# A GNN layer on one core: edge pipeline one step deeper behind the running sums, update product ahead of the flips of h, node's last addition at the end of its step

## The edit

The edge groups' update is handled one step later: TensorE flips the sums of group s-5 at the head of its step, and makes the update product of s-5 ahead of the flips of h(s-1). ScalarE copies the flipped sums right after `ht`; its squares of the product take group s-6 and its relu s-8. VectorE norms and mixes group s-7, with the norm (gamma, beta) moved from the end of the step to behind the message's norm, and adds the relu's result for group s-9. The refills of the ring are spread over 36 groups instead of 40. The node step does its last addition for group s-6 at its end, instead of s-7 in its middle.

```diff
@@ -52,7 +52,7 @@
 RING = 32
 EARLY = 5
 AHEAD = 8
-REFILLED = 40
+REFILLED = 36
 EPS = 1e-5
 FAR = float(1 << 20)
 NO_NODE = 1 << 17
@@ -646,9 +646,6 @@
                     gain(dve, nd, g, 2)
                 if live(s.back(1), NG):
                     minus_mean(dve, nd, s.back(1), G)
-                f = s.back(7)
-                if live(f, NG):
-                    final(dve, nc.vector, nd, f, o[:, f.at % 4])
                 if new:
                     L.begin(dve, s)
                     L.mark(row_stats(L, s, xload[:, s.at % XS, 2:4], 2))
@@ -669,6 +666,9 @@
                         last = mix_row(g, k, hrow[:, g.at % 4], xload[:, g.at % XS], o[:, g.at % 4])
                     one_mark(nd["mix"], dve, g, last)
                     beta(dve, nd, g, t_buf[:, g.at % 4], be_upd)
+                f = s.back(6)
+                if live(f, NG):
+                    final(dve, nc.vector, nd, f, o[:, f.at % 4])
 
             def border_columns():
 
@@ -823,7 +823,7 @@
 
 
             def edge_step(s):
-                g, m = s.back(6), s.back(4)
+                g, m = s.back(7), s.back(4)
                 fin, new, summing = live(g, EG), live(s, EG), live(m, EG)
                 q = s.back(3)
                 if live(q, EG):
@@ -845,7 +845,7 @@
                     gain(dve, ed, g, 2)
                 if live(s.back(1), EG):
                     minus_mean(dve, ed, s.back(1), 2 * G, -0.5)
-                f = s.back(8)
+                f = s.back(9)
                 if live(f, EG):
                     final(dve, nc.vector, ed, f, o[:, f.at % 4])
                 q = s.back(3)
@@ -855,6 +855,14 @@
                     ed["rstd"].after(dve, s)
                     one_mark(ed["gamma_m"], dve, q, by_std(acc[:, q.at % 4], pm, s.at % 4, 2 * G, g_msg))
                     beta(dve, ed, q, acc[:, q.at % 4], be_msg, G, "beta_m", "gamma_m")
+                if fin:
+                    if beyond(g, 4):
+                        dve.wait_ge(s_scat[g.at % 4], g.rounds(16 * G))
+                    else:
+                        dve.wait_ge(s_st[g.at], 16 * len(range(g.at, NG, 4)))
+                    ed["rstd"].after(dve, s)
+                    one_mark(ed["gamma"], dve, g, by_std(t_buf[:, g.at % 4], py[:, g.at % 2], s.at % 4, 3 * G, g_upd))
+                    beta(dve, ed, g, t_buf[:, g.at % 4], be_upd)
                 if new:
                     L.begin(dve, s)
                     dve.wait_ge(s_gdst[s.at % 4], s.rounds(G * 16, G * 16))
@@ -867,10 +875,6 @@
                         acc[:, q.at % 4], acc[:, q.at % 4], 0.0, weights.unsqueeze(2).to_broadcast([P, G, H]),
                         ALU.max, ALU.mult))
                 if fin:
-                    if beyond(g, 4):
-                        dve.wait_ge(s_scat[g.at % 4], g.rounds(16 * G))
-                    else:
-                        dve.wait_ge(s_st[g.at], 16 * len(range(g.at, NG, 4)))
                     ed["gain"].after(dve, g)
                     fat = slot_base(dve, g)
                 if summing:
@@ -895,13 +899,8 @@
                 if new:
                     L.wait()
                     moment(L, s, 2 * G, 2)
-                if fin:
-                    ed["rstd"].after(dve, s)
-                    one_mark(ed["gamma"], dve, g, by_std(t_buf[:, g.at % 4], py[:, g.at % 2], s.at % 4, 3 * G, g_upd))
-                if fin:
-                    beta(dve, ed, g, t_buf[:, g.at % 4], be_upd)
-
-            run_steps(dve, node_step, NG, 7, 9, 8, first=4, beside=edge_step)
+
+            run_steps(dve, node_step, NG, 6, 9, 8, first=4, beside=edge_step)
 
             z = Group(0)
             tx, th = tail_x.unsqueeze(1), tail_h.unsqueeze(1)
@@ -920,7 +919,7 @@
                     one_mark(tl["nb"], dve, z, nc.vector.scalar_tensor_tensor(
                         tail_nb[:, :], tail_mv[:, 0, 0:1], -1.0, tail_rs[:, 0:1], ALU.mult, ALU.mult))
 
-            run_steps(dve, edge_step, EG, 8, 2 * EUN, EUN, first=7, beside=tail_step)
+            run_steps(dve, edge_step, EG, 9, 2 * EUN, EUN, first=6, beside=tail_step)
 
             tl["msg"].after(dve, z)
             dve.wait_ge(s_tf, 16)
@@ -983,8 +982,8 @@
             def edge_step(s):
                 if live(s.back(1), EG):
                     ed["stats"].after(act, s.back(1))
-                if live(s.back(6), EG):
-                    ed["post"].after(act, s.back(6))
+                if live(s.back(7), EG):
+                    ed["post"].after(act, s.back(7))
                 if live(s.back(3), EG):
                     ed["square_m"].after(act, s.back(3))
                 logs(act, ed, s, 4 * G, 1.0 / H)
@@ -995,10 +994,13 @@
                 rstds(act, ed, s, 4 * G)
                 if live(g, EG):
                     one_mark(ed["ht"], act, g, nc.scalar.activation(ht_dst[:, (g.at + NG) % 4, :], pt[:, 1, :], ACT.Copy))
-                if live(s.back(7), EG):
-                    gated_relu(act, ed, s.back(7))
-                if live(s.back(5), EG):
-                    post(act, ed, s.back(5), (s.at + 1) % 4, 3 * G, G, 1.0)
+                g = s.back(5)
+                if live(g, EG):
+                    evacuate(ed, g, at_[:, g.at % 2, :], pa[:, :], ACT.Copy, "at", "aflip")
+                if live(s.back(8), EG):
+                    gated_relu(act, ed, s.back(8))
+                if live(s.back(6), EG):
+                    post(act, ed, s.back(6), (s.at + 1) % 4, 3 * G, G, 1.0)
                 g = s.back(1)
                 if live(g, EG):
                     ed["nb"].after(act, g)
@@ -1008,9 +1010,6 @@
                     H_.mark(h_rows(g, hrow[:, (g.at + NG) % 4], slot(g, 0, at), 0))
                 if live(g, EG):
                     H_.mark(h_rows(g, h_dst[:, (g.at + NG) % XS], slot(g, 1, at), G))
-                g = s.back(4)
-                if live(g, EG):
-                    evacuate(ed, g, at_[:, g.at % 2, :], pa[:, :], ACT.Copy, "at", "aflip")
                 if live(s.back(2), EG):
                     ed["msg"].after(act, s.back(2))
                     one_mark(ed["square_m"], act, s.back(2), squares(pm, (s.at + 1) % 4, 2 * G, G, 1, 1.0))
@@ -1035,7 +1034,7 @@
                     one_mark(tl["h"], act, z, nc.scalar.activation(tail_h, tail_x, ACT.Relu, bias=tail_nb[:, :],
                                                                    scale=tail_rs[:, 0:1]))
 
-            run_steps(act, edge_step, EG, 7, 2 * EUN, EUN, first=6, beside=tail_step)
+            run_steps(act, edge_step, EG, 8, 2 * EUN, EUN, first=6, beside=tail_step)
 
             evacuate(tl, z, ht_dst[:, 0, 0:H], pt[:, 0, 0:H], ACT.Copy, "ht", "flip")
             evacuate(tl, z, at_[:, 1, 0:H], pa[:, 0:H], ACT.Copy, "at", "aflip")
@@ -1095,6 +1094,10 @@
                     one_mark(nd["upd"], pe, g, last)
 
             def edge_step(s):
+                g = s.back(5)
+                if live(g, EG):
+                    ed["sum"].after(pe, g)
+                    one_mark(ed["aflip"], pe, g, flip(pa[:, :], acc[:, g.at % 4]))
                 g = s.back(2)
                 if live(g, EG):
                     ed["ht"].after(pe, g)
@@ -1107,16 +1110,7 @@
                         last = nc.tensor.matmul(pm[:, k, :], ht_dst[:, (g.at + NG) % 4, k * H:(k + 1) * H], w_all[:, 1, :],
                                                 start=False, stop=k == G - 1)
                     one_mark(ed["msg"], pe, g, last)
-                g = s.back(4)
-                if live(g, EG):
-                    ed["sum"].after(pe, g)
-                    one_mark(ed["aflip"], pe, g, flip(pa[:, :], acc[:, g.at % 4]))
-                g = s.back(1)
-                if live(g, EG):
-                    ed["h"].after(pe, g)
-                    flip(pt[:, 0, :], hrow[:, (g.at + NG) % 4])
-                    one_mark(ed["flip"], pe, g, flip(pt[:, 1, :], h_dst[:, (g.at + NG) % XS]))
-                g = s.back(4)
+                g = s.back(5)
                 if live(g, EG):
                     if beyond(g, 2):
                         ed["gamma"].after(pe, g.back(2))
@@ -1131,13 +1125,18 @@
                         last = nc.tensor.matmul(py[:, g.at % 2, k, 0:H + 1], ht_dst[:, (g.at + NG) % 4, k * H:(k + 1) * H],
                                                 w_u1[:, :], start=False, stop=k % 2 == 1)
                     one_mark(ed["upd"], pe, g, last)
+                g = s.back(1)
+                if live(g, EG):
+                    ed["h"].after(pe, g)
+                    flip(pt[:, 0, :], hrow[:, (g.at + NG) % 4])
+                    one_mark(ed["flip"], pe, g, flip(pt[:, 1, :], h_dst[:, (g.at + NG) % XS]))
 
             node_step(Group(0))
             node_step(Group(1))
             pe.wait_ge(s_b3, 16)
             pe.wait_ge(s_prep, WEIGHTS)
             run_steps(pe, node_step, NG, 2, 9, 8, first=2, beside=edge_step)
-            run_steps(pe, edge_step, EG, 4, 2 * EUN, EUN, first=2)
+            run_steps(pe, edge_step, EG, 5, 2 * EUN, EUN, first=2)
 
 
             z = Group(0)
```

## What the kernel has to compute

```python
h = relu(layernorm(x))
em = relu(LN(concat(h[src], h[dst]) @ msg_w + msg_b) * msg_g + msg_beta) * edge_weight
msgs = segment_sum(em, dst); counts = segment_sum(1, dst)
messages = msgs / (counts + 1e-8)            # 0 where a node has no edge
gate = sigmoid(h @ gate_w + gate_b)
h_new = relu(LN(concat(h, messages) @ upd_w + upd_b) * upd_g + upd_beta)
out = x + gate * h_new + (1 - gate) * h
```

## Baseline

| | before |
|---|---|
| median of 3 runs | 1020.2 us (1019.88 to 1020.75) |
| the profiled execution's own time, its span | 1017.71 us, 1016.0 us |
| busy: VectorE, ScalarE, TensorE, GpSimd | 944.9, 874.6, 700.3, 681.8 us |
| VectorE busy in 60 to 450 us (nodes) | 389.24 of 390.00 us |
| VectorE busy in 500 to 560 us, granted clock | 47.59 of 60.00 us, 0.87 |
| VectorE busy in 560 to 750 us, granted clock | 181.15 of 190.00 us, 0.91 |
| VectorE's waits in 450 to 1016 us: `nb` (L379) for ScalarE's `rs` | 17.9 us in 37 waits, the longest 4.1 |
| the same: `work` (L441) for ScalarE's `rs` | 4.6 us in 2 waits |
| the same: `cw` (L832), put down to issue | 7.2 us in 3 waits |
| the same: the tail for the gathered running sums (L927) | 4.3 us, once |

### Its profile

One profiled execution on the slowest core, in us unless ns is written; L12 is line 12 of the kernel. 1 busy time (PEld: TensorE's weight loads), 2 busy tenths in 40 slices (PEclk: granted clock), 3 DMA queues, 4 the chain that ended last, 5 costly groups with the idle time before them and its releaser, 6 DMA issues.

```text
span 1016.0 us, 20909 instructions
## 1 busy us (share of the span) xinstructions
PE 700.3 (69%) x3696; PEld 543.6 (54%) x3696; DVE 944.9 (93%) x4103; ACT 874.6 (86%) x3664; POOL 681.8 (67%) x602
## 2 busy tenths in 40 slices
PE   1877777677777777777476776866766676677740
PEld 1555555555555555555365665655655565556630
DVE  6999999999999999999769999998998999999990
ACT  2899999999999999999778888888888897888860
POOL 5788888888888888100344777777776777677564
PEclk9999999755555555556579989898999999989975
DMA  4255455455455455332122221221212122121110
GB/s 142 76 156 152 149 154 152 148 155 151 148 155 153 147 154 152 119 114 82 52 63 73 66 73 60 71 71 60 67 62 70 56 68 69 55 67 59 57 60 22
DMA packets 56029, 100.67 MB, mean 99 GB/s; under 512 B 13728, under 2 KB 15600, under 8 KB 55948
## 3 DMA queue, kind: packets, MB, share of 16 engines
q1 hardware_dynamic: 35766, 64.54, 17.5%
q0 software_dynamic: 18912, 34.84, 14.4%
q10 hardware_dynamic: 1270, 0.53, 0.3%
HBM read 52.34 MB, written 51.45 MB: 102 GB/s over the span
## 4 chain that ended last, share of the span: by engine, by line
DVE 57%; issue 18%; ACT 13%; PE 5%; DVEq 4%; POOL 2%; ACTq 1%; DMA 0%; SPq 0%; POOLq 0%
DVE work L430 10%; DVE st L344 9%; DVE work L441 8%; ACT junk L393 6%; DVE acc L441 5%; DVE work L447 5%; DVE acc L885 5%; PE pa L1056 3%; DVE mv L350 3%; DVE work L452 2%; POOL out L557 2%; DVEq L109 1%; DVE gt L423 1%; DVE omg L426 1%; DVEq L344 1%
## 5 line engine op out<-in xcount | busy, mean ns | idle before, releaser
L552 POOL DMA_INDIRECT ring<-in_x,src_i x196 | 229.6, 1172 | 174.6 <-ACT hrow L386 108.9
L552 POOL DMA_INDIRECT ring<-in_x,gidx x196 | 237.6, 1212 | 59.8 <-issue 59.8
L557 POOL DMA_INDIRECT out<-work,sidx x196 | 210.1, 1072 | 87.5 <-issue 56.1
L1056 PE MATMUL pt<-ident,hrow 128*128 128x128 f32 x588 | 143.2, 391 | 118.2 <-ACT hrow L386 115.2
L1093 PE MATMUL py<-w_u,work 128*128 128x129 f32 x784 | 202.7, 439 | 0.0
L409 ACT ACTIVATE work<-work,gt 128x128 f32<-128x128 f32 x589 | 199.7, 403 | 2.5 <-DVE work L447 2.5
L1093 PEld LDWEIGHTS py<-w_u,work 128*128 128x128 f32 x784 | 174.0, 326 | 40.0 <-issue 40.0
L1056 PEld LDWEIGHTS pt<-ident,hrow 128*128 128x128 f32 x588 | 96.6, 197 | 147.2 <-ACT hrow L386 138.3
L386 ACT ACTIVATE hrow<-xload,nb,rs 128x128 f32<-128x128 f32 x392 | 161.6, 484 | 14.9 <-DVE nb L379 8.0
L441 DVE SCALAR_TENSOR_TENSOR work<-py,rs,g_upd 128x128 f32<-128x128 f32 x588 | 163.8, 342 | 4.6 <-ACT rs L373 4.6
L393 ACT ACTIVATE junk<-py 128x128 bf16<-128x128 f32 x588 | 150.5, 266 | 7.7 <-PE py L1131 7.6
(11 more groups left out here) (151 smaller groups left out, 1541.2 us busy)
## 6 DMA issues: line engine op xcount, KB each, us to landing
xload<-in_x SPq DMA_DIRECT2D x98, 256.0 KB, 3.3
out<-work SPq DMA_DIRECT2D x98, 256.0 KB, 2.0
running_sums<-acc SPq DMA_DIRECT2D x49, 256.0 KB
ring<-in_x,src_i POOLq DMA_INDIRECT x196, 3.2
ring<-in_x,gidx POOLq DMA_INDIRECT x196, 3.3
out<-work,sidx POOLq DMA_INDIRECT x196
w_all<-in_L_gnn_msg_w ACTq DMA_DIRECT2D x1, 128.0 KB
w_all<-in_L_gnn_upd_w ACTq DMA_DIRECT2D x1, 128.0 KB
```

Of the source, the lines that this page charges most:

```text
L552: pool.indirect_dma_start(out=dest, out_offset=None, in_=rows, in_offset=bass.IndirectOffsetOnAxis(ap=idx, axis=0), **(if_tail if rows is ...
L557: pool.indirect_dma_start(out=out, out_offset=bass.IndirectOffsetOnAxis(ap=idx, axis=0), in_=rows, in_offset=None, **if_tail).then_inc(s, 16)
L1056: last = nc.tensor.transpose(dest[:, k * H:(k + 1) * H], rows[:, k, :], ident[:, :])
```

## Timing with the edit

Change in run time: +1.0%.

The changed kernel takes 1030.73 us (1027.01 to 1034.67, 8 runs) against 1020.37 us (10 runs): 1.0103 times as long, 95% interval 1.0086 to 1.0119. Slower, and above the range that was forecast. The profiled execution took 1030.65 us, its span is 1028.8 us.

A forecast was written before the change was run, and what follows sets the result against it. VectorE was taken to bound the edge steps (busy 198.66 of 210 us), with the node steps full; 1020.2 - 5 - 3.5 + 1.5, nothing for the nodes, and 1 us allowance for half clock gave 1014.2 us, range 1006 to 1025.

The forecast's parts named there:

- the allowance for the half clock: Edge steps: 1 us added to the sum for TensorE's half clock.
- The cycle: Edge steps: rs, message norm, both products, flips, copy, next rs take 8.8 us, under VectorE's 9.2; fits at full clock.
- the way to a slower kernel: Half clock: cycle about 14 us, 2 us lost in some six steps after nodes, about 1028 us; slower 0.26.
- The moved addition there changes nothing that can be seen: Node steps: full at 389.24 of 390 us, so moving their last addition gains nothing.
- The gain from VectorE's waits for `rs`: Edge steps: 5 us gained from 6.2 between 600 and 960 us, 3 to 4 of the 16 left.
- The idea that taking TensorE's and ScalarE's waits away helps: Edge steps: waits of 68.0 and 42.3 us leave the step; most buys nothing, only VectorE's rs wait gains.
- The drain: Edge pipeline's end: one step more, about 4 us of update work, which the fill lacks; net 1 to 2 us lost.

## Looking back

### Why the prediction was wrong

The forecast was 1014.2 us, range 1006 to 1025; it came out at 1030.73. Two parts of the change had large effects of opposite signs, and the forecast put the one at nothing and the other at 1 us.

**The main cause of the loss is a cycle over three engines that the new order closes, and that is too long wherever TensorE's clock drops to half.** `rs` (the reciprocal deviations, from ScalarE) lets VectorE make `nb`, the last addition and the message norm; that frees the PSUM for TensorE's message product; behind it TensorE now makes the update product, and only then flips h; ScalarE copies the flips ahead of the next `rs`. At full clock this takes 8.3 us (from `rs` at 794.28 to the end of the flips at 802.06 us, and 0.5 us for the copy), less than VectorE's own list, which takes 9.14 us outside the loop and 9.42 in it. Where TensorE begins at half clock, products and flips take 8.40 instead of 5.55 us (805.93 to 814.33 against 796.51 to 802.06), the cycle takes 11.15 us, and VectorE waits.

Of 41 steps of the changed kernel those at full clock took 9.14 to 9.58 us, those at a mean clock of 0.83 took 9.81 to 9.93, and those at 0.69 or 0.70 took 11.07 to 11.34. Over 35 steps the mean was 10.32 us against 9.81 before: 17.9 us lost. With the edge part alone the kernel took 1040.93 us, 21 us above before.

Two runs bear the cycle out. Taking a 0.6 us addition out of it, moved to another place in VectorE's step, brought the time from 1030.73 to 1017.4 us, with the same work and depth, and the long steps from 11.1 to 11.3 us down to 10.6 to 11.0. With eight transposes that no result needs put into TensorE's gap (1023.7 us in all) the clock stayed full up to some 610 us, and the steps there took 9.14 us with VectorE busy all the time, where the changed kernel took 9.8 to 9.9; once the clock fell, steps of 9.4 and 11.1 us came in turn. That it is TensorE's order that closes the cycle is read from the timeline: putting the old order back needed a wait that made another, longer cycle (1112.32 us), so it was not tested by itself.

**The step of the prediction that failed is the allowance for the half clock.** The cycle was found and written down and judged by the full clock, where it does fit: it was put at 8.8 us against 9.2 us of VectorE's work, and measured 8.3 against 9.1 to 9.4. The low clock got 1 us in the sum. It was thought to matter only in some six steps after the nodes, at 2 us a step, and that only as the way to a slower kernel. The mechanism and the size (1.7 us more in a long step) were right and the place was wrong: 25 of the 41 steps had part of their time at half clock, up to the end, and the middle 35 alone lost 17.9 us. The page of before showed slices of 8 and 9 tenths all through the edge steps, and at a loop's turn the timeline had half-speed matmuls. They cost little there (9.6 to 10.0 us instead of 9.5 in the steps they held up), since the flips of h did not stand behind the products. With the node part alone the clock was 0.92 and 0.88 in 700 to 800 and 800 to 900 us, and most steps still took 9.5 to 9.6 us.

**"The moved addition there changes nothing that can be seen" was wrong.** VectorE was busy 389 of 390 us in the nodes, and that was taken for work. It was the other large miss, and by luck it went the other way: with the edge part alone the kernel took 1040.93 us, 10 us further from the forecast. With the move alone the kernel took 1007.68 us, 12.3 us less. The spans of VectorE's instructions overlap, so a full row of them can hide gaps between their starts. In the kernel before, from `nb` to the addition and on to the statistics:

```profile
302.08 0.34 DVE L379 SCALAR_TENSOR_TENSOR nb<-mv,rs 128x4 f32<-128x4 f32 x1
302.28 0.69 DVE L452 TENSOR_TENSOR work<-work 128x512 f32<-128x512 f32 x1
302.89 0.48 DVE L344 BATCH_NORM_STATS2 st<-xload 128x6 f32<-128x128 f32 x2
...
306.82 0.34 DVE L379 SCALAR_TENSOR_TENSOR nb<-mv,rs 128x4 f32<-128x4 f32 x1
307.14 0.69 DVE L452 TENSOR_TENSOR work<-work 128x512 f32<-128x512 f32 x1
```

and after, with the addition behind the long `beta`:

```profile
305.86 0.69 DVE L447 TENSOR_TENSOR work<-work,be_upd 128x512 f32<-128x512 f32 x1
306.46 0.69 DVE L452 TENSOR_TENSOR work<-work 128x512 f32<-128x512 f32 x1
307.07 0.17 DVE L420 TENSOR_SCALAR e<-ge 128x4 f32<-128x4 f32 x1
...
307.66 0.34 DVE L379 SCALAR_TENSOR_TENSOR nb<-mv,rs 128x4 f32<-128x4 f32 x1
307.74 0.48 DVE L344 BATCH_NORM_STATS2 st<-xload 128x6 f32<-128x128 f32 x2
```

Behind the short `nb` the addition starts 0.20 to 0.32 us later, the statistics in its place only 0.08; behind `beta` the addition starts at 0.60 us, just where the next instruction started before (0.61). The node step goes from 4.75 (301.48 to 306.23) to 4.60 us (302.47 to 307.07). It is not the clock: with 1.00 granted to both, VectorE did 419 instructions in 90 us before and 429 with the move; and the moved form did 1818 in 380 us at 0.50, as many as at 1.00 (1817). That the gap is the price of the addition's two waits on semaphores, hidden behind a long instruction and bare behind a short one, is argued from these starts, and no run tests it alone. The Trainium skill, page "Perfetto Trace Analysis", section "Identifying Dependency Chains", says that an instruction that waits on several engines may get extra semaphore instructions ahead of it. The addition waits on VectorE's own mix and on ScalarE's relu, and the trace agrees: between `nb` and the addition VectorE's sequencer has two register instructions (302.10 and 302.19 us), the second with a wait; behind `beta` the two ahead of the addition (306.23 and 306.35 us) run while `beta` does.

**The gain from VectorE's waits for `rs`** did not come. The forecast took 5 us from them in 600 to 960 us and 3 to 4 more ahead of that; the waits of `nb` rose from 17.9 to 30.6 us. The idea that taking TensorE's and ScalarE's waits away helps was right at full clock: 9.14 us against 9.5 us a step outside the loop, 9.42 against 9.53 in it.

**The drain was mis-sized.** Fill and drain together were put at 1 to 2 us; they measured 1.1 and 7.8. The last steps take part in the cycle too: up to 968.52 us VectorE waits 3.24 us for `rs`. Then the finished groups come to GpSimd close together, and it issues their scatters back to back, one each 1.3 us or so. The gather of the running sums for the tail stands behind sixteen of them (eight before) and is issued at 1005.49 us, 59.1 us after the start of the 46th edge step, where it was 51.3 us before (992.72): all of the 7.8 us lies ahead of it. How they divide between the cycle and the later last additions was not tested.

What stays open is why the clock is lower with the new order. TensorE's waits are gathered in one gap of 2.3 to 2.7 us a step, where before they lay in two. But after a gap of 2.33 us it began at full clock and after one of 2.74 us at half, and with the gap filled the clock still fell from 0.97 to 0.84. The Trainium skill, page "TensorE: Matmul & The Clock Gate", section "What's actually happening", says that the clock is set by how busy the engine has been of late. The trace does not agree in that plain form: in 600 to 900 us TensorE was busy 203.77 us at a clock of 0.94 before, 212.13 at 0.90 with the node part alone, 218.01 at 0.83 in the changed kernel and 241.40 at 0.86 with the gap filled. A lower clock makes the busy time longer by itself, and no run here shows whether the added transposes count for the clock as products do.

### What to carry to other kernels

When a change reorders one engine's list, write down every cycle that it closes over the engines and work out its length at TensorE's half clock as well as at the full one; a cycle that fits at full clock (8.3 of 9.4 us here) can still set the pace wherever the clock drops (11.15 us), and a short instruction taken out of it shortens every long step (0.6 us taken out gave about 0.4 here). A stage that shows 99% busy may still have slack between instruction starts: compare start with start, and put an instruction with waits behind a long one. A change in several parts should be run in parts: here one was worth -12 us and the other +21.

### What the hardware showed that was not expected

- A VectorE stage busy 389.24 of 390.00 us became 3% quicker (4.75 to 4.60 us a step) without less work.
- TensorE's granted clock in the nodes was recorded as 0.50 in one execution and 1.00 in another of the same node steps, and their pace was the same (1818 and 1817 VectorE instructions in 380 us); so was the length of the update product's matmuls (442 and 443 ns), though in the edge steps the two levels show (0.64 and 0.39 us for a pair of matmuls).
- In the loop of the edge steps VectorE's list took 9.42 us and outside it 9.14, both without a wait and at full clock.
- With eight more transposes a step in TensorE's gap, its clock was 0.97 in 564 to 619 us and 0.84 in 729 to 849 us, with the same instructions in each step.
